# Dividing the exponentials by their sums on VectorE before they are turned, in the two 16x64-head attention layers

## The edit

VectorE multiplies the exponentials in place by the inverse of their row's sum (`normalise`), a scalar per partition there, before TensorE turns them. The widening on GpSimd, the turning of the spread inverses, their copy and the product with them are gone; ScalarE copies the weighed values to SBUF instead. In the unmasked layer the exponentials are turned two steps after their scores instead of one, and the values are weighed three steps after instead of two; `pr` has one more buffer there. In the causal layer ScalarE takes over the copy of the second head's turned exponentials from VectorE, and the adding of 1e-8 to the sums is an instruction group of its own. The diff, cut to its core:

```diff
+    TURN, WEIGH = (1, 2) if causal else (2, 3)
+    NPR = TURN + 2
...
-        rinv = [sb(f"rinv{i}", [P, TB, 2, DH]) for i in range(3)]
-        pr = [sb(f"pr{i}", [P, 2, TB, S]) for i in range(3)]
+        pr = [sb(f"pr{i}", [P, 2, TB, S]) for i in range(NPR)]
-        psOR = ps("psOR", [P, 2, S])
+        psO = ps("psO", [P, S])
...
-                if 0 <= n - 1 < NN:
-                    widen(n - 1)                                    # GpSimd
...
             def copy_turned(n):                                     # VectorE, causal
                 wait(dve, pv_done, n - 1)
-                for r in range(2):
-                    dve.wait_ge(p_turned, 2 * n + r + 1)
-                    nc.vector.tensor_copy(prT[n % 2][:, r, 0:WB], psT[r][:, 0:WB]).then_inc(prT_ready, 1)
+                dve.wait_ge(p_turned, 2 * n + 1)
+                nc.vector.tensor_copy(prT[n % 2][:, 0, 0:WB], psT[0][:, 0:WB]).then_inc(prT_copied[0], 1)
...
-            def combine(n):
...
-                nc.vector.tensor_tensor(aoT[b % 2][:, j], psOR[:, 0], spread[n % 2][:], ALU.mult).then_inc(ao_ready, 1)
+            def normalise(n):
+                dve.wait_ge(inverted, n + 1)
+                for r in range(2):
+                    for t in range(TB):
+                        part = pr[n % NPR][:, r, t, 0:(t + 1) * P if causal else S]
+                        ins = nc.vector.tensor_scalar(part, part, inv[:, n % 4, t, r:r + 1], None, ALU.mult)
+                    ins.then_inc(normalised, 1)
...
                 if causal and 0 <= n - 2 < NN:                      # VectorE's step
                     copy_turned(n - 2)
+                if not causal and 0 <= n - 2 < NN:
+                    normalise(n - 2)
+                if causal and 0 <= n - 1 < NN:
+                    enlarge(n - 1)
                 if 0 <= n < NN:
-                    maxima(n)
+                    maximum(n, 0)
+                if 0 <= n - 1 < NN:
+                    invert(n - 1)
+                if 0 <= n < NN:
+                    maximum(n, 1)
+                if causal and 0 <= n - 1 < NN:
+                    normalise(n - 1)
                 for group in early[n]:
                     for job in group:
                         read(job)
-                if 0 <= n - 1 < NN:
-                    invert(n - 1)
-                if 0 <= n - 2 < NN:
-                    combine(n - 2)
...
             def turn_probs(n):                                      # TensorE
                 for r in range(2):
-                    pe.wait_ge(exp_ready, 2 * n + r + 1)
-                    wait(pe, prT_ready, 2 * (n - 1) + r + 1)
+                    pe.wait_ge(normalised, 2 * n + r + 1)
+                    wait(pe, prT_copied[r], n)
...
-            def spread_inverse(n):
...
                 if 0 <= n < NN:
                     scores(n)
-                if 0 <= n - 2 < NN:
-                    spread_inverse(n - 2)
                 for group in early[n]:
                     run(group)
-                if 0 <= n - 2 < NN:
-                    weigh(n - 2)
+                if 0 <= n - WEIGH < NN:
+                    weigh(n - WEIGH)
                 if causal and 0 <= n < NN:
                     block_later(n)
                 for group in late[n]:
                     run(group)
-                if 0 <= n - 1 < NN:
-                    turn_probs(n - 1)
+                if 0 <= n - TURN < NN:
+                    turn_probs(n - TURN)
...
+            def copy_weighed(n):                                    # ScalarE, after exps(n + WEIGH)
...
+                nc.scalar.copy(aoT[b % 2][:, j], psO[:]).then_inc(ao_ready, 1)
```

More of the change, by code:

```diff
@@ L347, in layer_attention_heads64 @@
         negm, ssum, inv = (sb(v, [P, 4, TB, 2]) for v in ("negm", "ssum", "inv"))
-        rinv = [sb(f"rinv{i}", [P, TB, 2, DH]) for i in range(3)]
-        pr = [sb(f"pr{i}", [P, 2, TB, S]) for i in range(3)]
+        pr = [sb(f"pr{i}", [P, 2, TB, S]) for i in range(NPR)]
         prT = [sb(f"prT{i}", [P, 2, 2 * S]) for i in range(2)]
         warm = sb("warm", [P, 1])
-        spread, aoT = [sb(f"spread{i}", [P, S]) for i in range(2)], [sb(f"aoT{i}", [P, NP, S]) for i in range(2)]
+        aoT = [sb(f"aoT{i}", [P, NP, S]) for i in range(2)]
         psS = [ps(f"psS{i}", [P, TB, S]) for i in range(3)]
         psT = [ps(f"psT{i}", [P, 2 * S]) for i in range(2)]
-        psOR = ps("psOR", [P, 2, S])
+        psO = ps("psO", [P, S])
         psA = [ps(f"psA{i}", [P, 2, S]) for i in range(2)]
         names = ("v_loaded", "rope_loaded", "o_loaded", "mask_set", "pool_chain", "dve_chain", "moments", "rooted", "first_h", "h_ready", "hi_ready", "added",
-                 "job_ready", "qk_ready", "s_ready", "negm_ready", "mask_done", "exp_ready", "p_turned", "prT_ready", "pv_done",
-                 "inverted", "rinv_ready", "r_ready", "spread_ready", "ao_ready")
+                 "job_ready", "qk_ready", "s_ready", "negm_ready", "mask_done", "exp_ready", "p_turned", "enlarged", "pv_done",
+                 "inverted", "normalised", "ao_ready")
         (v_loaded, rope_loaded, o_loaded, mask_set, pool_chain, dve_chain, moments, rooted, first_h, h_ready, hi_ready, added,
-         job_ready, qk_ready, s_ready, negm_ready, mask_done, exp_ready, p_turned, prT_ready, pv_done,
-         inverted, rinv_ready, r_ready, spread_ready, ao_ready) = (sem(n) for n in names)
-        bank_read = [sem(f"bank_read{i}") for i in range(2)]
+         job_ready, qk_ready, s_ready, negm_ready, mask_done, exp_ready, p_turned, enlarged, pv_done,
+         inverted, normalised, ao_ready) = (sem(n) for n in names)
+        bank_read, prT_copied = [sem(f"bank_read{i}") for i in range(2)], [sem(f"prT_copied{i}") for i in range(2)]
         half_loaded, wq_scaled = sem("half_loaded"), [sem(f"wq_scaled{i}") for i in range(2)]
@@ L445, in rotate @@
                 nc.gpsimd.tensor_tensor(qk[b % 2][:, j], rotc[n % 2][:], rots[n % 2][:], ALU.add).then_inc(qk_ready, 1)
[L447 to L450, removed]
             if not causal:
@@ L514, in read, with maximum @@
                     nc.vector.tensor_copy(V[b % 2][:, t, half * 512:(half + 1) * 512], bank[:].rearrange("p a c -> p (a c)")).then_inc(free, 1)
-            def maxima(n):
+            def maximum(n, r):
+                g = 2 * n + r
                 wait(dve, exp_ready, 2 * (n - 3))
-                for r in range(2):
-                    g = 2 * n + r
-                    dve.wait_ge(s_ready, g + 1)
-                    nc.vector.tensor_reduce(negm[:, n % 4, :, r], psS[g % 3][:], AX.X, ALU.max, negate=True).then_inc(negm_ready, 1)
+                dve.wait_ge(s_ready, g + 1)
+                nc.vector.tensor_reduce(negm[:, n % 4, :, r], psS[g % 3][:], AX.X, ALU.max, negate=True).then_inc(negm_ready, 1)
@@ L536, in combine, with enlarge @@
-            def combine(n):
[L537 to L540, removed]
-                nc.vector.tensor_tensor(aoT[b % 2][:, j], psOR[:, 0], spread[n % 2][:], ALU.mult).then_inc(ao_ready, 1)
+                dve.wait_ge(p_turned, 2 * n + 1)
+                nc.vector.tensor_copy(prT[n % 2][:, 0, 0:WB], psT[0][:, 0:WB]).then_inc(prT_copied[0], 1)
+            def enlarge(n):
+                dve.wait_ge(exp_ready, 2 * n + 2)
+                nc.vector.tensor_scalar(ssum[:, n % 4], ssum[:, n % 4], 1e-8, None, ALU.add).then_inc(enlarged, 1)
@@ new lines, in invert @@
+            def invert(n):
+                if causal:
+                    dve.wait_ge(enlarged, n + 1)
+                else:
+                    dve.wait_ge(exp_ready, 2 * n + 2)
+                nc.vector.reciprocal(inv[:, n % 4], ssum[:, n % 4]).then_inc(inverted, 1)
+            def normalise(n):
+                dve.wait_ge(inverted, n + 1)
+                for r in range(2):
+                    for t in range(TB):
+                        part = pr[n % NPR][:, r, t, 0:(t + 1) * P if causal else S]
+                        ins = nc.vector.tensor_scalar(part, part, inv[:, n % 4, t, r:r + 1], None, ALU.mult)
+                    ins.then_inc(normalised, 1)
@@ L667, in turn_probs @@
                             at = k * S + (t - k if causal else t) * P
-                            ins = nc.tensor.transpose(psT[r][:, at:at + P], pr[n % 3][:, r, t, k * P:(k + 1) * P], m.ident[:])
+                            ins = nc.tensor.transpose(psT[r][:, at:at + P], pr[n % NPR][:, r, t, k * P:(k + 1) * P], m.ident[:])
                     ins.then_inc(p_turned, 1)
@@ L675, in weigh @@
                         await_read(pe, ("V", b, 2 * (j // 4) + i))
-                pe.wait_ge(spread_ready, n + 1)
+                wait(pe, ao_ready, n)
                 for k in range(2):
@@ L681, in weigh @@
                         hd = 2 * j + r
-                        pe.wait_ge(prT_ready, 2 * n + r + 1)
-                        ins = nc.tensor.matmul(psOR[r * DH:(r + 1) * DH, 0, first:S], V[b % 2][:, k, hd * DH:(hd + 1) * DH], prT[n % 2][:, r, k * S:k * S + width], start=(k == 0), stop=(k == 1))
```

(22 more changed lines are left out.)

## The program it belongs to

```python
def _L2_attn_ref(x, Wq, Wkv, Wo, bo):          # layer 6; q, k, v: [b, 16, 256, 64]
    s = jnp.einsum('bhid,bhjd->bhij', q * scale, k)
    gm = jax.lax.stop_gradient(jnp.max(s, axis=-1, keepdims=True))
    causal_mask = jnp.triu(jnp.ones((N, N), bool), 1)
    p = jnp.where(causal_mask, 0.0, jnp.exp(s - gm))
    num = jnp.einsum('bhij,bhjd->bhid', p, v)
    out = num / (jnp.sum(p, axis=-1, keepdims=True) + EPS)
    out = out.transpose(0, 2, 1, 3).reshape(B, N, H * Dh)
    return out @ Wo + bo

def _L3_attn_ref(...):                          # layer 9
    q = _apply_rope_subspace(q, DR)
    k = _apply_rope_subspace(k, DR)
    scores = jnp.einsum('bhqd,bhkd->bhqk', q, k) * scale
    attn = jax.nn.softmax(scores, axis=-1)
    out = jnp.einsum('bhqk,bhkd->bhqd', attn, v)
    out = out.transpose(0, 2, 1, 3).reshape(b, s, H * DH)
    return out @ w_out.T + residual
```

## Baseline

| what | value |
|---|---|
| median of three runs | 2209.34 us (2208.55 to 2212.76) |
| the profiled execution: span | 2205.0 us |
| its mean granted TensorE clock | 0.926 of full |
| PE busy over the span | 1954.8 us (89%) |
| DVE, ACT, POOL busy over the span | 1396.6, 1111.8, 672.8 us |
| PE, DVE, ACT, POOL busy in 1100 to 1150 us (causal layer) | 48.76, 32.63, 26.84, 9.73 us, clock 1.00 |
| PE, DVE, ACT, POOL busy in 1690 to 1740 us (unmasked layer) | 49.04, 31.27, 31.71, 19.69 us, clock 1.00 |
| causal layer's scores, first to last start | about 1040 to 1353 us |
| unmasked layer's scores, first to last start | about 1521 to 1870 us |

### Its profile

The page is one execution under the profiler, slowest core; times in us unless marked ns, Lnnn a source line. Parts: engine busy times, 40 slices in busy tenths (PEclk is TensorE's granted clock), DMA queues, the critical chain, the costliest instruction groups (busy, mean ns, idle before and its releaser), DMA issues. The chain is left out here.

```text
span 2205.0 us, 37324 instructions
## 1 busy us (share of the span) xinstructions
PE 1954.8 (89%) x12447; PEld 1164.0 (53%) x12447; DVE 1396.6 (63%) x3189; ACT 1111.8 (50%) x2819; POOL 672.8 (31%) x965
## 2 busy tenths in 40 slices
PE   6779999989997788867999998887999999699996
PEld 3535455434443455645666666665666666344443
DVE  6468889745453665487666666675666665566673
ACT  4325555644431467333555554432666666266763
POOL 7453432111102441300111111734433332523312
PEclk9959999999998799888999999896999999699997
DMA  1044132088661331001000000101000000443421
GB/s 43 4 106 92 49 81 52 2 200 198 155 155 31 93 89 39 26 10 38 2 1 1 2 1 5 36 23 45 1 1 1 1 1 1 107 90 76 87 55 31
DMA packets 118059, 111.96 MB, mean 51 GB/s; under 512 B 56165, under 2 KB 93840, under 8 KB 115856
## 3 DMA queue, kind: packets, MB, share of 16 engines
q1 hardware_dynamic: 79984, 91.76, 17.4%
q0 software_dynamic: 4608, 16.78, 3.1%
q10 hardware_dynamic: 33280, 1.05, 0.7%
HBM read 93.36 MB, written 15.20 MB: 49 GB/s over the span
## 5 line engine op out<-in xcount | busy, mean ns | idle before, releaser
L1126 DVE TENSOR_REDUCE L_xattn_mx<-L_xattn_psS 128x1 f32<-128x512 f32 x512 | 326.3, 683 | 119.3 <-PE L_xattn_psS L1264 115.5
L1374 ACT ACTIVATE L_xattn_PT<-L_xattn_psT 128x512 f32<-128x512 f32 x512 | 283.2, 600 | 95.6 <-PE L_xattn_psT L1276 89.9
L747 ACT ACTIVATE L_attn_pr<-L_attn_psS,L_attn_negm 128x256 f32<-128x256 f32 (+1 forms) x512 | 221.9, 445 | 52.8 <-PE L_attn_psS L658 34.2
L1264 PE MATMUL L_xattn_psS<-L_xattn_KR,L_xattn_QR 72*128 72x512 bf16 x512 | 212.4, 420 | 33.2 <-DMA L_xattn_QR<-L_xattn_q_parts 16.7
L521 DVE TENSOR_REDUCE L_attn_negm<-L_attn_psS 128x2 f32<-128x512 f32 x256 | 165.0, 686 | 116.4 <-PE L_attn_psS L648 116.2
L1276 PE MATMUL L_xattn_psT<-L_xattn_QR,L_xattn_KR 75*128 75x256 bf16 x1024 | 197.8, 278 | 3.8 <-ACT L_xattn_PT L1374 1.6
L1290 PE MATMUL L_xattn_psO<-L_xattn_PT,L_xattn_V 128*32 128x256 f32 x2048 | 190.9, 394 | 3.1 <-ACT L_xattn_PT L1374 1.1
L648 PE MATMUL L_attn_psS<-L_attn_qk 64*128 64x256 f32 x1024 | 145.6, 402 | 9.3 <-ACT L_attn_pr L747 9.2
L2296 DVE TENSOR_TENSOR L_ffn_act<-L_ffn_act,L_ffn_cwb 128x512 f32<-128x512 f32 x128 | 85.1, 689 | 100.6 <-ACT L_ffn_act L2464 76.7
L445 POOL TENSOR_TENSOR L_attn_qk<-L_attn_rotc,L_attn_rots 128x512 f32<-128x512 f32 x64 | 81.1, 1267 | 209.9 <-DVE L_attn_rotc L509 160.8
L2464 ACT ACTIVATE L_ffn_act<-L_ffn_psU 128x512 f32<-128x512 f32 (+1 forms) x132 | 78.4, 597 | 131.8 <-PE L_ffn_psU L2395 127.9
(11 more groups left out here) (625 smaller groups left out, 3889.2 us busy)
## 6 DMA issues: line engine op xcount, KB each, us to landing
L_ffn_cwb<-L_ffn_weights_by_expert SPq DMA_DIRECT2D x32, 512.0 KB
L_ffn_cwb<-L_ffn_weights_by_expert POOLq DMA_DIRECT2D x32, 512.0 KB, 10.0
L_xattn_KR<-L_xattn_k_parts SPq DMA_DIRECT2D x84, 192.0 KB
L_xattn_QR<-L_xattn_q_parts SPq DMA_DIRECT2D x28, 288.0 KB
L_xattn_k_parts<-L_xattn_ks SPq DMA_DIRECT2D x48, 128.0 KB, 2.4
L_attn_QR<-L_attn_q_parts SPq DMA_DIRECT2D x14, 288.0 KB
L_attn_KR<-L_attn_k_parts SPq DMA_DIRECT2D x42, 96.0 KB
L_xattn_q_parts<-L_xattn_qs SPq DMA_DIRECT2D x48, 64.0 KB, 2.1
```

What stands on the lines that cost most here:

```text
L747: ins = nc.scalar.activation(pr[n % 3][:, r, t, 0:width], psS[(2 * n + r) % 3][:, t, 0:width], ACT.Exp, bias=negm[:, n % 4, t, r:r + 1], a ...
L1126: nc.vector.reduce_max(mx[:, b % 2, u, hd:hd + 1], psS[n % 2][:], AX.X).then_inc(s_used, 1)
L1264: ins = nc.tensor.matmul(psS[n % 2][:, i * keys:(i + 1) * keys], QR[b % NB][0:PAIR, hd, t * P:(t + 1) * P], KR[b % NB][0:PAIR, hd, :], sta ...
L1374: nc.scalar.activation(PT[n % NPT][:, 2 * u:2 * u + 2], psT[i % NPS][:], ACT.Exp).then_inc(exp_ready, 1)
```

## Forecast, written ahead of the run

The prediction took TensorE to bound both layers. From 2209 us it took off 41.6 us for TensorE's shorter queue and added back 23 us for VectorE's division meeting GpSimd's addition: about 2190 us, range 2167 to 2214.

## On the chip

The kernel now needs 0.68% less time.

The changed kernel takes 2194.65 us (median, 2191.7 to 2199.55) against 2211.52 us (2208.55 to 2213.98) before: 16.9 us less, ratio 0.9932, 95% interval 0.9912 to 0.9952, five runs of each. The profiled execution spans 2191.2 us (2205.0 before), mean granted clock 0.926 as before. PE is busy for 1915.1 us (1954.8 before), DVE 1467.6 (1396.6), ACT 1122.0 (1111.8), POOL 626.8 (672.8).

What follows compares the result with a forecast made beforehand.

Steps and rivals of the forecast that it cites:

- TensorE as the bound: Both layers: TensorE sets the pace, busy 49.04 of 50 us in the unmasked layer and 48.76 of 50 in a causal one.
- What leaves TensorE's queue: Both layers: the two turnings of the spread inverses leave TensorE's path, saving 23.7 + 17.9 = 41.6 us.
- The causal term: Causal layer: TensorE's queue loses 0.28 us a step over 64 steps; most of 17.9 us was expected as gain.
- The unmasked term: Unmasked layer: TensorE's queue loses 0.37 us a step over 64 steps, a gain of 23.7 us before any collision.
- the collision: Unmasked layer: VectorE's division meets GpSimd's addition of rotated halves in 24 of 64 steps, giving back 23 us.
- The division fits into VectorE's idle time: Unmasked layer: VectorE's added 1.17 us a step fits its idle time before the row maxima, 82.7 us for 57 steps.

## Review

### Why the prediction was right, and which of its terms were mis-sized

The forecast was 2190 us, 19 us faster; measured were 2194.65 us, 16.9 us faster. The main cause: before, TensorE's queue set the pace of both layers, and it lost the turning of the spread inverses, which gave 10.6 us in the causal layer; in the unmasked layer the gain of TensorE was given back, all but 1.5 us, because VectorE's division met GpSimd's addition of the rotated halves. With the addition alone put behind the division, and all work kept, the kernel took 2177.68 us and the unmasked layer 323.8 in place of 344.4 us. With the change in the causal layer alone the kernel took 2195.53 us. The other 5 us or so lie outside the two layers and are not put down to the change (below).

- TensorE as the bound: right. It was busy for 97% of both layers' spans before (311.8 of 321.5 us and 334.7 of 345.9), and the causal layer's pace is still its own (49.06 of 50 us from 1100 to 1150). In the unmasked layer it no longer is after the change: 43.61 of 50 us from 1640 to 1690, with VectorE at 41.64.
- What leaves TensorE's queue, 0.28 us a causal step and 0.37 us an unmasked one, 41.6 us in all: the length of one group was taken and not that of the stretch around it. The causal term was mis-sized: scores to weighing fell by 0.18 us (2.30 to 2.12), as the projection's share rose from 0.96 to 1.06 when the inverses no longer stood ahead of it; 64 x 0.18 = 11.5 us, and the layer became 10.6 us shorter, not 17.9. The unmasked term was the wrong size for a step and near for the layer, which was luck. Plain steps fell by 0.57 or 0.66 us (4.53 or 4.62 to 3.96): the turned inverses, on the whole array, had stood between two groups on 64-row tiles, and each of these now takes 0.96 in place of about 1.06. Without the waits for VectorE a sequence of eight steps became 4.6 us shorter, 37 us over the layer. But with the collision out of the way, and the waits that remain, the layer became 22.1 us shorter (345.9 to 323.8), against the forecast's 23.7. The Trainium skill, TensorEngine Tiling (Array Packing), Key Properties, says that a change of tiling mode drains TensorE. The traces agree in the sign: where the number of such changes in a step stayed, in the causal layer, the turned inverses' going was worth 0.18 us, and where two changes went with them, in the unmasked one, at least 0.57, an estimate of 0.2 us a change; that the drain is the cause was not tried.
- The division fits into VectorE's idle time: right. With the unmasked division cut to one column the layer took 321.2 us, against 323.8 with the whole division and no collision.
- The collision, 24 of 64 steps that give back 23 us: right in kind and nearly in price, wrong in count and place. 36 of 64 groups of divisions met the addition and were stretched, from 1.13 to as much as 2.18 us, and the collision cost 20.6 us of the layer. Plain steps in which it happened still ran at 3.96 us; the delay of VectorE ran up over one or two of them and was paid at the next value or output job, which waits for a projection bank that VectorE had yet to read (2.12 us at the longest in the four sequences from 1640 us, 0.45 before). Some 4.3 of the 20.6 us came by way of TensorE's clock: close to the end of three such waits it fell to half for 3.4 us, and the sequences around them took 45.0 to 45.3 us in place of 43.75. The forecast had no such term. The kernel before and the three variants kept the full clock through the layer from 1538 us on; but other waits as long passed without a drop, and whether a wait brings one was not tried. The Trainium skill, SBUF — State Buffer, Who interferes with whom, has VectorE, in a two-port mode that a tensor_scalar can take, and GpSimd share one pair of ports that the one holds for a whole instruction while the other stands still, and says that a tensor_reduce never takes part on this chip. The trace agrees: 1.27 us of addition cost the division 1.03 us, and beside row maxima the addition took 1.26 us and the maxima 0.69 and 0.66.
- The sum came out near by luck. The forecast had 17.9 us in the causal layer and 0.7, net, in the unmasked one, 18.6 in all; measured in the traces were 10.6 and 1.5, 12.1 in all. About 7 us too much for the causal layer was nearly made up by some 5 us outside both layers. In the unmasked one two errors met: of the 37 us that TensorE's work became shorter, 31 went into larger waits for projection banks (39.6 us over the layer against 8.3, 19.2 against 3.6 in four of its eight sequences) and 4.3 into the three sequences with the lower clock, which leaves little more than the 1.5 measured.

Some 5 us of the 16.9 lie outside the two layers' spans (the traced executions differ by less, 13.8 us). The stretch between them took 159.3 us in the trace of the changed kernel and 163.6 in that of before. But with the same work issued there it took 165.9 and 166.0 us in the two variants that differ from the changed kernel in the unmasked layer alone, and the granted clock in it was 0.85 in the changed kernel and 0.81 in those two (0.82 before). So these 5 us are not put down to the change; why the clock in that stretch differs from run to run stays open.

### What to carry to other kernels

Measure what a group on TensorE is worth from the start of the group ahead of it to the start of the group behind it: with it gone, its neighbours change length. When work moves to VectorE, look at what GpSimd does in the same microsecond and put GpSimd's work beside VectorE's reads of PSUM: one wait on a semaphore was worth 17 us here (2194.65 to 2177.68), as much as the whole change. Look for the price of a late engine not where it falls behind but at the next job that needs a buffer from it. And before a sum that came out near is trusted, compare it term by term, with the granted clock of each stretch beside the times.

### What the runs showed of the hardware that was not expected

Back-to-back divisions of VectorE don't keep GpSimd out: the addition's bar starts 0.2 us after the first of four, while that one (0.35 us) runs, and the other three wait for it, 2.16 us in place of 1.13. On TensorE, a step's scores (eight matmuls on 64-row tiles) start 0.96 us ahead of a projection on 64-row tiles, and about 1.06 ahead of a group on the whole array; a projection on 64-row tiles took 0.96 behind the scores and about 1.06 behind the turned inverses.
